# Four operations moved within their stages, the mixed columns loaded in two halves, and the router's spread between two banks

**Trace summary.** How to read it: one execution, slowest core, us unless ns; L and a number is a source line. 1 busy time by engine, 2 the same in 40 slices (tenths; PEclk the granted TensorE clock), 3 DMA queues, 4 the chain that set the end, 5 groups by cost and what they waited for, 6 DMA issues and landing times. The chain is left out here.

```text
span 1621.7 us, 33226 instructions
## 1 busy us (share of the span) xinstructions
PE 1433.4 (88%) x14386; PEld 962.7 (59%) x14386; DVE 746.1 (46%) x1342; ACT 564.3 (35%) x823; POOL 331.2 (20%) x434
## 2 busy tenths in 40 slices
PE   6577888888888887757999999999999999999997
PEld 3345555555555554536657666676576666766764
DVE  2247777777777787565352141141231311411403
ACT  1366565566666555225531112211111121111110
POOL 2245444444444444201210000000000000000000
PEclk9688899988999898868999999999999999999999
DMA  9323333333333322425632011020020010200100
GB/s 349 135 91 94 110 111 111 114 117 107 112 109 120 107 70 74 145 73 203 234 104 79 1 42 38 1 79 1 1 79 1 25 55 1 78 1 1 53 1 27
DMA packets 75353, 131.86 MB, mean 81 GB/s; under 512 B 10440, under 2 KB 43976, under 8 KB 75208
## 3 DMA queue, kind: packets, MB, share of 16 engines
q1 hardware_dynamic: 69520, 116.52, 22.1%
q10 hardware_dynamic: 5688, 13.22, 2.2%
HBM read 93.01 MB, written 18.87 MB: 69 GB/s over the span
## 5 line engine op out<-in xcount | busy, mean ns | idle before, releaser
L1213 DVE TENSOR_TENSOR hT<-h,hT 128x512 bf16<-128x512 f32 x80 | 54.9, 694 | 463.0 <-ACT hT L1139 462.2
L1378 PE MATMUL yb<-down_hi,hT 128*128 128x512 bf16 x1024 | 238.8, 379 | 0.0
L1160 ACT ACTIVATE h<-ub 128x512 f32<-128x512 f32 x64 | 38.2, 597 | 425.4 <-PE ub L1361 425.3
L1378 PEld LDWEIGHTS yb<-down_hi,hT 128*128 128x128 bf16 x1024 | 100.2, 98 | 110.9
L1361 PE MATMUL ub<-xT_hi,up_hi 128*128 128x256 bf16 x1024 | 132.8, 273 | 9.7 <-DVE h L1278 8.4
L1361 PE MATMUL ub<-xT_hi,up_lo 128*128 128x256 bf16 x1024 | 132.7, 273 | 0.0
L1361 PE MATMUL ub<-xT_lo,up_hi 128*128 128x256 bf16 x1024 | 132.7, 273 | 0.0
L1378 PE MATMUL yb<-down_lo,hT 128*128 128x512 bf16 x512 | 121.0, 379 | 0.0
L869 PE MATMUL pvbank<-vbd,probsT 128*32 128x136 f32 x1024 | 60.5, 308 | 67.4 <-DMA vbd<-nbv 41.5
L1361 PEld LDWEIGHTS ub<-xT_hi,up_hi 128*128 128x128 bf16 x1024 | 99.5, 98 | 27.7 <-DVE h L1278 9.7
L1361 PEld LDWEIGHTS ub<-xT_lo,up_hi 128*128 128x128 bf16 x1024 | 100.2, 98 | 11.6
(11 more groups left out here) (213 smaller groups left out, 2581.0 us busy)
## 6 DMA issues: line engine op xcount, KB each, us to landing
vbd<-vT SPq DMA_DIRECT2D x224, 68.0 KB
x_tiles<-in_x SPq DMA_DIRECT2D x16, 512.0 KB, 6.5
ctxa<-in_ctx SPq DMA_DIRECT2D x16, 512.0 KB, 7.3
ctxT<-in_ctx_t SPq DMA_DIRECT2D x16, 512.0 KB, 3.8
ctxc<-in_ctx SPq DMA_DIRECT2D x16, 512.0 KB, 3.7
cmix<-in_ctx_mix SPq DMA_DIRECT2D x16, 512.0 KB, 4.5
x_scratch<-x3o ACTq DMA_DIRECT2D x16, 512.0 KB, 3.4
x_tiles<-x_scratch SPq DMA_DIRECT2D x16, 512.0 KB, 5.6
```

What stands on the lines that cost most here:

```text
L1160: act.activation(h32[b][:], ub[:, b, :], ACT.Relu).then_inc(S["relu_done"], 1)
L1213: dve.tensor_tensor(half_[:, 1, :], h32[b][:], half_[:, 0, :], ALU.subtract).then_inc(S["hid_lo"], 1)
L1378: ins = pe.matmul(yb[:, r, HALF * h:HALF * h + HALF], hT[n % 2][:, xa, k, P * r:P * r + P], w[wa][:, k0 + k, HALF * h:HALF * h + HALF], st ...
```

**Starting point.**

| what | before |
|---|---|
| median of three runs | 1622.82 us (1622.4 to 1623.2) |
| profiled execution: own time, span | 1623.3 us, 1621.7 us |
| busy: TensorE, its weight loads, VectorE, ScalarE, GpSimd | 1433.4, 962.7, 746.1, 564.3, 331.2 us |
| granted TensorE clock, mean of the span | 0.932 |
| 60 to 640 us (pipeline full): TensorE busy, clock | 471.72 of 580 us, 0.88 |
| 301.6 to 315.9 us (around the turn of a step): TensorE busy, clock | 9.13 of 14.3 us, 0.76 |
| 315.9 to 337.2 us (the rest of the step): TensorE busy, clock | 20.02 of 21.3 us, 1.00 |
| load of `cmix` (512 KB): from issue to landing | 4.5 us (3.6 to 5.4) |

**Task.**

```python
x = x + tanh(g_xattn[0]) * L0_xattn(ctx, ctx, layernorm(x))
x = x + tanh(g_ffn[0])   * L0_ffn(layernorm(x), ...)     # int8-like quantised gate, up, down
x = x + tanh(g_xattn[1]) * L1_xattn(layernorm(x), ctx, ...)
x = x + tanh(g_ffn[1])   * L1_ffn(layernorm(x), ...)
...
def L1_xattn(x, cond, ...):          # 8 heads of 16, a window of 16 positions
    q, k, v = Wq @ x + bq, Wk @ cond + bk, Wv @ cond + bv
    k_win, v_win = k[:, :, idx], v[:, :, idx]       # idx[t, w] = t + w, padded
    attn = softmax(sum_d q * k_win * hd ** -0.5)
    return Wo @ (sum_w attn * v_win) + bo
...
def L1_ffn(h, ...):
    routing_weights, _ = top_k(h @ gate_w, 2)
    shared = relu(h @ up_w) ** 2 @ down_w
    moe = (h @ fc1_w) @ expert_w * sum(routing_weights)
    return layernorm(shared + moe @ fc2_w) * gamma + beta
```

**Patch.**

- `cmix` is loaded in two halves: units 0 and 1 in the middle of the step before, once that step's windows of units 0 and 1 are made; units 2 and 3 at the end, as before. The windows of units 0 and 2 each wait for their half.
- ScalarE: the exponential of unit 2 moves ahead of three operations; the copy of windows 3 and the exponential of unit 3 move ahead of the normalisation `xn2`; the copy `qsb` of q moves ahead of the normalisation of the next tile.
- TensorE: the windows of unit 3 move ahead of the values of unit 2.
- Second phase: `spread` moves from behind both banks of `first(g, 0)` to between them.

```diff
@@ sync, step
                     if C:
                         place_v(c, 0)
                         place_v(c, 1)
+                    if live(i - 2, T):
+                        if C:
+                            sp.wait_ge(S["vT_done"], UNITS * c + 2)
+                        sp.dma_start(cmix[:, 0:2], mixed_of(i - 2)[:, 0:2]).then_inc(S["cmix_in0"], 16)
                     if i + 1 < T:
                         sp.wait_ge(S["sim_done"], i + 1)
                         sp.dma_start(ctxT[:], ctx_t[i + 1]).then_inc(ctxT_in, 16)
...
                     if live(i - 2, T):
-                        sp.dma_start(cmix[:], ctx_mix[i - 2].rearrange("p (u b n) -> p u b n", u=UNITS, b=2)) \
-                            .then_inc(S["cmix_in"], 16)
+                        sp.dma_start(cmix[:, 2:4], mixed_of(i - 2)[:, 2:4]).then_inc(S["cmix_in1"], 16)
@@ scalar, step
                     if B:
                         round_up(b, 1)
+                    if C:
+                        exponential(c, 2)
                     if i + 1 < T:
                         sum_a(i + 1)
...
                         act.activation(kp[:, PAD:PAD + D], big0[:], ACT.Identity, bias=bkc[:]) \
                             .then_inc(S["k_copied"], 1)
-                    if C:
-                        exponential(c, 2)
...
+                    if C:
+                        copy_v(c, 3)
+                        exponential(c, 3)
                     if DD:
                         act.wait_ge(S["rstd_c"], d + 1)
...
                         act.activation(xn2[:], x2[p][:], ACT.Identity, bias=stats[2][:, 13:14],
                                        scale=stats[2][:, 15:16]).then_inc(S["xn2_ready"], 1)
-                    if C:
-                        copy_v(c, 3)
-                        exponential(c, 3)
                     if B:
                         act.wait_ge(S["gact_ready"], b + 1)
                         act.activation(sig[:], gact[:], ACT.Tanh, scale=0.5).then_inc(S["tanh_done"], 1)
-                    if i + 1 < T:
-                        normalise_a(i + 1)
                     if DD:
                         act.wait_ge(S["q_done"], d + 1)
...
                         act.activation(qsb[:], big1[:], ACT.Identity, bias=bqc[:], scale=HD ** -0.5) \
                             .then_inc(S["q_copied"], 1)
+                    if i + 1 < T:
+                        normalise_a(i + 1)
@@ tensor, windows and step
-                    if u == 0:
-                        pe.wait_ge(S["cmix_in"], 16 * (c + 1))
+                    if u in (0, 2):
+                        pe.wait_ge(S[f"cmix_in{u // 2}"], 16 * (c + 1))
...
                     if C:
                         scores(c, 3)
+                        windows(c, 3)
                         values(c, 2)
-                        windows(c, 3)
@@ tensor, second phase: first and the loop over groups
                         ins.then_inc(S["first_done"], 1)
+                        if ch == 0 and b == 0:
+                            spread(g)
...
                     first(g, 0)
-                    spread(g)
                     for ch in range(1, NC):
```

More of the change, by code:

```diff
@@ L297, in flamingo @@
             tbankb = tbank[:].bitcast(BF16)
-            names = """cmix_in ctxc_in0 ctxc_in1 a_sum a_mean a_square a_order a_ready var_b var_c pow_b pow_c rstd_b rstd_c
+            names = """cmix_in0 cmix_in1 ctxc_in0 ctxc_in1 a_sum a_mean a_square a_order a_ready var_b var_c pow_b pow_c rstd_b rstd_c
                 xn_ready xnT_done xnT_copied sim_done sim_max sim_exp simp_ready context_done x1_ready
@@ L360, in place_v, with mixed_of @@
                             sp.dma_start(dst[r, :, s], src[r]).then_inc(arrived, 16)
+                def mixed_of(t):
+                    return ctx_mix[t].rearrange("p (u b n) -> p u b n", u=UNITS, b=2)
                 def step(i, p, turn):
```

**After the run.** Change in run time: -4.8%.

The changed kernel takes 1544.9 us (1543.4 to 1546.0), against 1623.0 us before on the same chip: a ratio of 0.9519, with a 95% interval of 0.9502 to 0.9535. That is 78 us faster; the forecast was 54 us, 1569 us with a range of 1545 to 1594.

What follows compares the result with a forecast made beforehand. TensorE's order was taken to set the first phase's pace, with two waits at each step's turn. Gains of 34 (`cmix`), 12 (`vbd`) and 8 us (second-phase spread) summed to 54 us, giving 1569 us, range 1545 to 1594.

Steps and rivals of the forecast that it cites:

- may recover and give more: First phase, around the turn of a step: the slow clock (0.76) might recover; no gain was put in the sum.
- 34 us for `cmix`: First phase, turn of each step: the second wait goes whole, 2.4 us a step, some 34 us over the phase.
- 12 us for part of the wait for `vbd`: First phase, turn of each step: the first wait, 3.0 us, shrinks by 0.7 to 1 us a step, some 12 us.
- The turned probabilities are now last to arrive: Turn of a step: after earlier `vT` copy and spreading, turned probabilities (345.02) arrive last, 0.7 us ahead of the values (345.71).
- VectorE as the cap: First phase, around the turn: VectorE, with about 4 us of slack a step, limits any further gain from a recovering clock.
- Windows 3 ahead of values 2 costs TensorE about 1 us: First phase: the new TensorE order costs about 1 us, mostly inside the wait that remains at the turn.
- The spread between the banks: Second phase: the earlier spread takes away TensorE's wait for the scaled bank, 8.4 us.
- The strongest way to the other side: Half load delays `vbd` about 2.2 us, reordered windows cost 1 us: 51 against 42 us gained, 1632 us; slower given 0.04.

**Why the prediction was wrong: right on the direction, wrong on the size.**

The forecast was 1569 us, with a range of 1545 to 1594, and the measured time 1544.9 us. The outcome has two main causes in the first phase. The change took idle time from TensorE (31.6 us, from 148.3 to 116.7), and with the long waits at the turn of each step gone, the granted clock no longer falls there, so the same matmuls take 38.1 us less (531.9 to 493.8 us of busy time, at a clock of 0.94 instead of 0.86). The second phase gives 10.4 us more.

- **The step that failed: the clock was left out of the sum.** The prediction named it as something that "may recover and give more" and put no figure on it, although the profile of before showed 0.76 around the turn against 1.00 in the rest of the step. It is the largest of the three terms. That it has a price of its own was shown in the kernel before, with its loads and its order untouched and 330 matmuls whose results nothing reads put into the two waits: the clock of the first phase went from 0.86 to 0.95 and the kernel from 1622.7 to 1600.75 us. The trace of before had the price: eight transposes that took 1.97 us behind the waits of one step took 1.09 us in a step where the clock had recovered by then. Over eleven full steps busy time fell from 352.6 to 324.9 us, 2.5 us a step; the rest of the 38.1 us fell at the start and the end of the pipeline.

  The Trainium skill, in "TensorE: Matmul & The Clock Gate", section "HAM oscillation — how this bites in real kernels", describes the same pattern: matmuls in bursts between waits for DMAs, each burst starting again at half clock, so that a wait costs more than its own length. The traces agree: behind the two waits for `vbd` and `cmix` the granted clock was 0.50 (311.5 to 314 us before), half of full speed, so 1.2 of 2.4 GHz.

- **The waits were counted too high.** The prediction added up the two waits that go, 34 us for `cmix` and 12 us for part of the wait for `vbd`, and had 46 us; for waits that come in their place it put nothing but about 1 us a step for the new order, most of it inside the wait that remains. Each of the two did go as told, and the one for `vbd` even further: the wait ahead of the values at the turn fell from 2.95 to 1.09 us, 1.9 us a step where 0.7 to 1 us was forecast. The turned probabilities are now last to arrive, as forecast, but they come sooner themselves: 1.0 us behind the end of the projection of q (320.86 against 319.82) and no longer 2.3 us (345.02 against 342.76). Yet total idle time fell by 31.6 us only, some 14 us short of the 46. Over the eleven full steps TensorE's listed waits show why. Gone are 32.9 us for `vbd`, 26.4 us for `cmix` and 8.0 us for turned probabilities ahead of the values of unit 2, some 67 us. In their place stand 12.0 us at the turn, 14.0 us for the bank that `quT` frees, 8.8 us for VectorE's subtraction, and 5.3 and 4.5 us for `qgT` and `simp`, some 45 us, of which 1.5 us were there before. So about two thirds of what went is waited for again, for ScalarE and VectorE, which TensorE has now caught up with.

- **VectorE as the cap, by about 4 us of slack a step, came near in size and is not shown as the cause.** A step fell by 4.5 us, from 38.23 to 33.77 us between the starts of two transposes, and waits for VectorE of 1.09 and 0.8 us a step stand in it. But no row gave the 4 us (over a full step of before VectorE was idle for 8.7 us), it is still idle for 4.3 us of a step after, and no run made VectorE faster or slower.

- **"Windows 3 ahead of values 2 costs TensorE about 1 us" was right on the wait and wrong on its worth.** The wait is there, 1.27 us. With that exchange alone undone the kernel had less idle time (by 5.5 us) and was still 7.7 us slower, at 1552.6 us: 2.15 us were then waited for in one piece at the turn, and in six of eleven full steps the clock fell behind it to a mean of 0.95. Between the profiled executions, 11.8 us apart, these eleven steps account for 3.8 us; nearly all the rest lies at the start and the end of the pipeline, and its cause was not shown.

- **The spread between the banks** was forecast at 8.4 us, from the listed wait of TensorE; the second phase became 10.4 us shorter, and of that wait 0.3 us is left. The term was sized about right. It was not run by itself, but the runs separate it: in the three kernels with the early spread the second phase takes 871.0 to 871.7 us, in the three without it 881.5 to 882.2 us, and the spread is the change's only edit to that phase.

- **The strongest way to the other side** did not come about. It had the half load in the middle of the step delay the pieces of `vbd` by about 2.2 us. With the mixed columns in halves as the only change the wait for `vbd` stayed at 3.0 us a step, and the kernel was 34 us faster, at 1589.1 us.

With the terms as measured the sum is 31.6 + 38.1 + 10.4 = 80.1 us of span. Two errors of the forecast partly cancel, and that was luck: it left out 38 us of clock and counted 14 us too much of waiting. Had the 38 us been counted as well, the forecast would have been 54 + 38 = 92 us, 1531 us, and too fast by about those 14 us.

The gain divides between the edits as follows, each put on top of the ones before it. The mixed columns in halves took the kernel from 1622.7 to 1589.1 us. ScalarE's moves and the spread together took it to 1552.6 us, and 10 of these 36 us are the second phase. The windows of unit 3 ahead of the values of unit 2 took it to 1544.9 us. In another order the shares may differ: with the halves alone taken out of the changed kernel it took 1576.1 us, 31 us more.

**What to carry to other kernels.**

Where a stretch shows a low granted clock behind waits, put a price on it: compare the durations of one kind of matmul there and where the clock is full, and add the difference to the worth of the waits. Comparing idle time and busy time of TensorE by stage, before and after, tells the two apart, since the instructions are the same; a variant with less idle time can still be the slower one. And waits that go are not the same as idle time that goes: here 67 us of waits went over eleven steps and some 45 us stand in their place, most of them waits for the engines that come next.

**What the runs showed of the hardware.**

One wait of 2.15 us at the turn of a step can be enough for the granted clock to fall. With the windows of unit 3 back in their old place, the groups of matmuls of the values took 0.41 to 0.44 us behind one such wait and 0.55 to 0.70 us behind the next, in steps otherwise alike. A wait does not lower the clock each time: with the mixed columns in halves as the only change, two of eleven full steps kept a clock of 1.00 with waits of 2.95 and 3.01 us in them. In the changed kernel, with 1.09 us waited for at the turn, all eleven full steps kept 1.00.

Work that nobody reads can make a kernel faster: 330 matmuls put into waits whose loads came no sooner took 22 us off it.
